# One more 512-column product in each recurrence step, and conv's stacking copies in two halves

## What was changed

Each recurrence step issues, after its own matmuls, one f16 product of 128x128 by 128x512 on a constant tile `filler` into bank 7. The pre-activations rotate over 4 banks instead of 8. In conv each stacking copy is issued as two, of 1056 columns each: the eight copies of the first half, then the eight of the second, each half with a semaphore of its own. The Toeplitz part `kk` 0 waits for the first half and `kk` 2 for the second; the first GELU and SyncE's next copy of `zs` also wait for the second.

```diff
@@ conv, sync
                     if high:
                         c, to = (j - 1) % 4, par if j == 0 else 1 - par
+                        sp.wait_ge(stacked[1], (b + 5 if nxt else b + 4) * 16 * 8)
+                        sp.sem_inc(s.sp_passed, 1)
                         sp.wait_ge(s.z_sb, (b + 4) * KK)
@@ conv, stack(job)
-                    for r in range(2):
-                        for q in range(2):
-                            src = t.zw[Q * (2 * r + q):Q * (2 * r + q) + Q, :]
-                            sp.dma_start(t.zz[C * r:C * r + Q, q, :], src).then_inc(s.stack, 16)
-                            sp.dma_start(t.zz[C * r + Q:C * r + C, q, 1:COLS], src[:, 0:COLS - 1]).then_inc(s.stack, 16)
+                    for u in range(2):
+                        lo, hi = COLS // 2 * u, COLS // 2 * (u + 1)
+                        first = max(lo, 1)
+                        for r in range(2):
+                            for q in range(2):
+                                src = t.zw[Q * (2 * r + q):Q * (2 * r + q) + Q, :]
+                                sp.dma_start(t.zz[C * r:C * r + Q, q, lo:hi], src[:, lo:hi]).then_inc(stacked[u], 16)
+                                sp.dma_start(t.zz[C * r + Q:C * r + C, q, first:hi], src[:, first - 1:hi - 1]).then_inc(stacked[u], 16)
@@ conv, tensor, toeplitz(job, c, kk)
-                    if kk == 0:
-                        hold(pe, s.passed, s.stack, (job + 1) * 16 * 8)
+                    if kk % 2 == 0:
+                        hold(pe, s.passed, stacked[kk // 2], (job + 1) * 16 * 8)
@@ conv, scalar, gelu(job, kk)
                     if kk == 0:
                         reached(act, s.yt, job * KK)
+                        act.wait_ge(stacked[1], (job + 1) * 16 * 8)
@@ recurrence
     NQ = 4
+    NS = 4
-        t = alloc(nc, ctx, "rn", dict(yx=([P, NCH, B], F32), up=([P, NH, HB], F32)))
+        t = alloc(nc, ctx, "rn", dict(yx=([P, NCH, B], F32), up=([P, NH, HB], F32), filler=([P, BK], F16)))
@@ recurrence, tensor
-                pe.wait_ge(s.zero, 1)
+                pe.wait_ge(s.zero, 2)
...
                         for k in range(0, C, Q):
-                            mm = pe.matmul(ps[k:k + Q, n % 8, 0:B], f.vw[:, k:k + Q], t.yx[:, n, :], start=True, stop=True)
+                            mm = pe.matmul(ps[k:k + Q, n % NS, 0:B], f.vw[:, k:k + Q], t.yx[:, n, :], start=True, stop=True)
                         mm.then_inc(s.pre, 1)
+                        pe.matmul(ps[:, NBANK - 1, :], t.filler[:, 0:P], t.filler[:, :], start=True, stop=True)
@@ recurrence, scalar
-                        act.activation(t.yx[0:C, (n + 1) % NCH, :], ps[0:C, n % 8, 0:B], ACT.Sigmoid).then_inc(s.y, 1)
+                        act.activation(t.yx[0:C, (n + 1) % NCH, :], ps[0:C, n % NS, 0:B], ACT.Sigmoid).then_inc(s.y, 1)
@@ recurrence, vector
                 dve.memset(t.yx[0:C, 0, :], 0.0).then_inc(s.zero, 1)
+                dve.memset(t.filler[:, :], 0.5).then_inc(s.zero, 1)
```

More of the change, by code:

```diff
@@ L368, in conv @@
         s = sems(nc, ctx, "conv", "xin0 xin1 xo0 xo1 zc0 zc1 st0 st1 u nl z_ps z_sb xt tp_ps gelu yt hi lo glu th gl sv sq pool "
-                                  "stack dec vps dout var ln rstd ml fin passed sp_passed")
+                                  "stk0 stk1 dec vps dout var ln rstd ml fin passed sp_passed")
+        stacked = (s.stk0, s.stk1)
         x_in, xo_in, z_copied, stored = (s.xin0, s.xin1), (s.xo0, s.xo1), (s.zc0, s.zc1), (s.st0, s.st1)
```

## What the kernel has to compute

```python
x = x + conv(_gn(x))            # encoder 64 -> 512, 32-tap SSM kernel per channel, GELU, GLU, LayerNorm, decoder
t = _to_tokens(x)               # 32 x 1024 tokens of 64
t = t + attention(_ln_t(t))     # landmark attention, 8 heads
t = t + ffn(_ln_t(t))

def ffn(x):                     # Wx = batch-normalised x @ W.T
    def step(yt, wx_t):
        yt = sigmoid(wx_t + yt @ V.T)
        return yt, yt
    _, ys = scan(step, zeros((32, 64)), Wx over the 1024 time steps)
    return ys
```

## The kernel as it stood

| | |
|---|---|
| median of 3 runs | 4515.04 us (4513.81 to 4515.71) |
| profiled execution, own time | 4486.09 us |
| its span | 4484.5 us |
| mean granted TensorE clock | 0.857 |
| PE busy | 3494.7 us (78%) |
| DVE busy | 2432.5 us (54%) |
| ACT busy | 1709.4 us (38%) |
| first matmul passes of the recurrence | from 3823.98 us |

### One profiled run, no edit

How to read it: one execution, slowest core, us unless ns; L and a number is a source line. 1 busy time by engine, 2 the same in 40 slices (tenths; PEclk the granted TensorE clock), 3 DMA queues, 4 the chain that set the end, 5 groups by cost and what they waited for, 6 DMA issues and landing times. The chain is left out here.

```text
span 4484.5 us, 105873 instructions
## 1 busy us (share of the span) xinstructions
PE 3494.7 (78%) x42622; PEld 1953.1 (44%) x42622; DVE 2432.5 (54%) x3696; ACT 1709.4 (38%) x3362; POOL 546.2 (12%) x475
## 2 busy tenths in 40 slices
PE   0379999999999999999993655599899987455554
PEld 0234444444444444444441345466666653222322
DVE  6255656666656666656644743377777765221121
ACT  0234444444443444444433300045445544333332
POOL 0001111111111111111111100022222210000000
PEclk9689999999999999999996756699999999555555
DMA  6554454444444444444504200000000000000000
GB/s 118 101 125 102 101 123 102 112 116 102 114 109 102 114 113 102 118 105 104 123 20 106 52 4 5 9 10 9 9 9 14 9 10 0 1 19 0 19 19 19
DMA packets 95127, 285.57 MB, mean 64 GB/s; under 512 B 34603, under 2 KB 42931, under 8 KB 74259
## 3 DMA queue, kind: packets, MB, share of 16 engines
q1 hardware_dynamic: 91347, 269.04, 25.4%
q0 software_dynamic: 3392, 10.89, 1.0%
HBM read 49.02 MB, written 25.37 MB: 17 GB/s over the span
## 5 line engine op out<-in xcount | busy, mean ns | idle before, releaser
L475 PE MATMUL ps<-conv_hi,cw_glu_hi 128*128 128x512 f16 x2048 | 782.7, 382 | 22.7 <-issue 21.4
L477 PE MATMUL ps<-conv_hi,cw_glu_lo 128*128 128x512 f16 x2048 | 780.8, 381 | 8.7 <-issue 8.7
L476 PE MATMUL ps<-conv_lo,cw_glu_hi 128*128 128x512 f16 x2048 | 780.6, 381 | 0.0
L1906 PE MATMUL ps<-rn_yx,fw_vw 128*32 128x32 f32 x4096 | 331.4, 252 | 315.7 <-ACT rn_yx L1917 313.5
L468 PE MATMUL ps<-conv_zz,cw_toep 64*32 64x64 f32 x16384 | 299.4, 221 | 137.6 <-DMA conv_zz<-conv_zw 106.2
L1906 PEld LDWEIGHTS ps<-rn_yx,fw_vw 128*32 128x32 f32 x4096 | 193.5, 141 | 453.7 <-ACT rn_yx L1917 451.3
L706 DVE STREAM_TRANSPOSE conv_y<-conv_zw 128x512 f32<-128x512 f32 x256 | 159.4, 680 | 422.4 <-ACT conv_zw L566 421.9
L468 PEld LDWEIGHTS ps<-conv_zz,cw_toep 64*32 64x32 f32 x16384 | 256.6, 109 | 270.2 <-issue 270.2
L1917 ACT ACTIVATE rn_yx<-ps 64x32 f32<-64x32 f32 x1024 | 194.6, 190 | 427.2 <-PE ps L1906 427.0
L566 ACT ACTIVATE conv_zw<-ps 128x512 f32<-128x512 f32 x256 | 151.2, 597 | 517.8 <-PE ps L468 517.8
L476 PEld LDWEIGHTS ps<-conv_lo,cw_glu_hi 128*128 128x128 f16 x2048 | 201.3, 98 | 285.6 <-issue 90.6
(11 more groups left out here) (336 smaller groups left out, 5651.9 us busy)
## 6 DMA issues: line engine op xcount, KB each, us to landing
conv_zz<-conv_zw SPq DMA_DIRECT2D x256, 264.0 KB, 5.1
conv_zz<-conv_zw SPq DMA_DIRECT2D x256, 263.9 KB, 5.3
conv_z<-conv_zs SPq DMA_DIRECT2D x64, 1024.0 KB, 6.6
conv_xio<-in_x_dram SPq DMA_DIRECT2D x64, 256.0 KB, 5.1
prep_xall<-in_x_dram SPq DMA_DIRECT2D x8, 1024.0 KB, 28.1
conv_tokens<-conv_xio POOLq DMA_DIRECT2D x32, 256.0 KB, 2.9
aw_x<-conv_tokens SPq DMA_DIRECT2D x8, 1024.0 KB, 22.6
attn_residual<-tn_res SPq DMA_DIRECT2D x32, 256.0 KB, 3.1
```

The lines of the kernel that those rows point to most:

```text
L475: pe.matmul(o, w.glu_hi[:, k, col], cell(t.hi, par, k, j), start=(k == 0), stop=False)
L476: pe.matmul(o, w.glu_hi[:, k, col], cell(t.lo, par, k, j), start=False, stop=False)
L477: return pe.matmul(o, w.glu_lo[:, k, col], cell(t.hi, par, k, j), start=False, stop=(k == CH - 1))
L1906: mm = pe.matmul(ps[k:k + Q, n % 8, 0:B], f.vw[:, k:k + Q], t.yx[:, n, :], start=True, stop=True)
```

## Expected

The prediction took the recurrence's alternating matmul passes and sigmoid, not any engine's throughput, to set the end. From 4515 us it took 90 for the recurrence and 25 for conv: 4400 us, 4350 to 4490 in 8 of 10 cases.

## Measured

The edit cost 1.0% of the run time.

| | before | after |
|---|---|---|
| median | 4514.43 us (4507.33 to 4515.71) | 4558.85 us (4555.23 to 4561.75) |
| ratio | 1 | 1.0101 (95% interval 1.0084 to 1.0119) |
| span of the profiled execution | 4484.5 us | 4556.8 us |
| first to last sigmoid of the recurrence | 644.6 us | 823.4 us |
| last GELU of conv starts at | 2247.7 us | 2117.1 us |

The account below looks back on a forecast made before the run.

Parts of the forecast that it names:

- this chain: Recurrence: four matmul passes 0.32 us and sigmoid 0.19 alternate, a step repeating every 0.62 us; 1024 steps about 630 us.
- the step that failed: Recurrence: the added product leaves TensorE nearly always busy, so its clock was expected to rise from 1.2 to 2.4 GHz.
- The prediction's own way to the slow side: Recurrence: clock stays 0.50, product delays each step 0.1 us, giving 4515 + 100 - 25 = 4590 us; slower overall 0.13.
- The estimate: Recurrence: the 512-column product takes about 0.43 us at half clock, filling TensorE's gap or overrunning it by up to 0.1.
- The gain at the full clock: Recurrence: four passes shrink to 0.22 us, saving 0.10 us a step, 100 us over 1024 steps, counted as 90.
- the 180 that was estimated: Recurrence: a 32-column pass at the full clock, scaled from conv's passes, estimated at 0.18 us against 252 ns.
- The 25: Conv: halved stacking copies let the first Toeplitz product start earlier; most of 106 us of waits stays, 25 us less.

## Looking back

### Why the prediction was wrong

**The measured outcome.** The kernel became 1.0% slower because the added product lengthened each of the 1024 steps of the recurrence from 0.615 to 0.79 us, 178.8 us from the first to the last sigmoid, while conv gave back about 130 us. With the recurrence's part alone the kernel took 4688.22 us against 4509.21 before (ratio 1.0395); with conv's part alone 4376.62 us (0.9705). Cut to 256 columns the product costs nothing: 4376.36 us. So the cause is the length of the 512-column product at the low clock, neither the presence of an added product nor the four banks.

**What bounds the recurrence.** The prediction said that matmuls and sigmoid take turns and that this chain sets the end. That was so before: 0.32 us of passes, 0.19 of sigmoid and the hand-overs make 0.615. After, it no longer was. TensorE's own work is 0.25 us until the product starts and 0.54 us in it, 0.79 together, and the sigmoid, done 0.23 us earlier, waits for nothing that matters.

**The clock: the step that failed.** The prediction said that TensorE, being nearly always busy, would get the full clock. In the profile it was busy 197.13 of 200 us, and the granted clock was 0.50, 1.2 GHz. A busy digit of 9 was not enough. The same loop with two products per step got 1.00 within four steps. With one product, and the loop entered at the full clock after 64 products back to back, the clock stayed at 1.00 through the first 64 steps, fell when TensorE stood 1.17 us behind ScalarE's table load, and did not rise again. With that stop filled by six more products per iteration the clock was 1.00 to the end and the kernel took 4315.80 us. So the mixture holds the clock and does not raise it. The changed kernel enters the loop at 0.50: in the batch normalisation ahead of it TensorE was busy 1.62 of 8 us, and there the clock fell. So it never had the full clock to hold. Why the clock does not rise although the records show TensorE nearly always busy is open. The records overlap (the product's lasts 0.61 us, but the next passes start 0.54 us after it), and no run here separates what in them counts.

The Trainium skill, TensorE: Matmul & The Clock Gate, Part 1, says that the gate opens according to how busy the engine has been recently. The rise with 64 products and with two per step agrees; with one product, 197.13 of 200 us in the records at 0.50 shows that the profile's busy time is not the measure of it.

**The price at the low clock.** The prediction's own way to the slow side had the product delay a step by 0.1 us, 100 us in all. The mechanism was right and the size too small: it was 0.175 us a step, 179 us. The estimate counted 0.43 us for the 512 columns; TensorE spent 0.54 in the product. The 0.11 on top come once per step: with two products per step a step at the low clock took 1.22 us, 0.43 more than with one, and at the full clock the two products took 0.54, which is twice 0.21 and again 0.11. The record of the product's weight load is as long, 0.10 us; whether the 0.11 are this load or a price of changing from the passes to the product, no run separates.

**The gain at the full clock.** The prediction put it at 0.10 us a step. Where the clock was 1.00 the four passes covered 0.26 instead of 0.32 us (the mean of a pass went from 252 to 206 ns, not to the 180 that was estimated), and a step took 0.545 us instead of 0.615: 0.07 us. Even in the run that held the clock throughout, the recurrence was 66 us shorter and not 90.

**Conv: mis-sized by five times.** The prediction had 25 us; the kernel with conv's part alone was 133 us faster. The 25 came from TensorE's waits that the profile ascribes to the stacking copies, 106 us, of which it let most stay. They fell from 106.2 to 41.7 us, 64.5 less: the 74.1 in the first blocks became 41.7, and the 32.1 behind them went altogether. The other waits of the Toeplitz and GLU products, all named "issue", were 61.2 us and stood in no term of the prediction; they went too. A third part is clock: before, it was 0.50 for 3.4 us at or just behind the end of eight of TensorE's stops in conv's loop, and it was 1.00 throughout that loop after. That is worth 14 us, an estimate: half of eight times 3.4. Against this, TensorE has a new wait in the first blocks, 14.6 us for a GELU that itself waits for the second half. Together this is about 125 of the 130.6 us by which conv's last GELU came earlier. From the sixth block on, a block (256 Toeplitz products and what runs beside them) took 31.4 to 37.2 us before and takes 31.4 to 31.6 after.

The doubling of the transfers cost little: a copy of 264 KB landed after a median of 5.1 us, one of 132 KB after 2.4. The GELU's new wait for the second half came to 69.4 us on ScalarE, mostly in the first blocks, and no wait of TensorE's followed in the loop.

Why the "issue" stops went is open. Fourteen of them lasted 2.7 to 3.5 us each, 42 us in all, and in every one a transfer of the instruction queue, about 1 us long, began 0.4 to 1.0 us into the stop. That points to a loading of the program that was exposed. Such transfers go on after the change (185 in the window from 290 to 2100 us, where it was 174), and TensorE does not stop at them. No run shows what in the halved copies brings that about.

**The sum.** 4515 - 90 - 25 became 4514 + 179 - 133, about 4560, and 4558.85 was measured. The prediction's slow case, 4590, comes near that by luck: its loss in the recurrence was 79 us too small and its gain in conv 108 us too small, and the two errors cancel in part.

### What to carry to other kernels

A filler product on TensorE must fit in the engine's gap at the clock that it will really have, with what comes on top of its columns (0.11 us here); check first at the low clock, and keep it shorter than the wait that it fills. Whether it changes the clock is to be read from the granted clock and not from the busy share: here 98.6% busy had 0.50. If a loop can hold the clock but not raise it, raise it just ahead of the loop and fill every stop of TensorE in it; here a table load of another engine, once in 64 steps, undid the rest.

When an engine's waits have several names, look at its whole idle time in the stage's loop: here the copies' own line had 29.6 of 86.6 us, and splitting the copies removed all of it.

### What the runs showed of the hardware that was not expected

- Raising and holding the clock are two things: the same mixture of work stayed at 0.50 for 823 us in one run and at 1.00 for 578 us in another, which entered the loop at 1.00 and had six products more in one step of 64.
- One stop of 1.17 us, at ScalarE's table load, in a loop that otherwise kept TensorE busy, brought 0.50; stops of up to 0.8 us in the loop with two products per step did not.
- ScalarE loads its table anew at each iteration of the recurrence's loop, 1.28 us each time, with one function in use.
- In conv's loop before the change, eight of fourteen stops of about 3 us had 3.4 us at a granted clock of 0.50 at or just behind their end.
- At half the clock a 32-column f32 pass took 252 ns and at full clock 206: the four of a step gain 0.06 us of 0.32, far from half.
